# A two-layer vision tower: the last stage's loop over 32 token tiles written out, gather offsets read from the table of places

**Profile.** How to read it: one execution, slowest core, us unless ns; L and a number is a source line. 1 busy time by engine, 2 the same in 40 slices (tenths; PEclk the granted TensorE clock), 3 DMA queues, 4 the chain that set the end, 5 groups by cost and what they waited for, 6 DMA issues and landing times. The chain is left out here.

```text
span 3454.9 us, 58221 instructions
## 1 busy us (share of the span) xinstructions
PE 2932.5 (85%) x18910; PEld 2540.3 (74%) x18926; DVE 2497.9 (72%) x6692; ACT 1513.0 (44%) x4364; POOL 923.5 (27%) x1149
## 2 busy tenths in 40 slices
PE   3776999999999999999958898889885899999920
PEld 3776888888888888888846777777774687878810
DVE  9986777777787887777756877787774736565635
ACT  5533444444444444444435565665564423333302
POOL 0002333333333333333312222222221252122145
PEclk9999999999999999999978999999996999999965
DMA  2212000000000000000010000000004414555545
GB/s 81 86 58 70 9 14 18 18 18 18 18 18 18 18 18 15 18 18 18 16 53 7 25 26 13 26 26 25 14 20 177 133 51 157 202 194 188 183 129 187
DMA packets 129827, 207.60 MB, mean 60 GB/s; under 512 B 75122, under 2 KB 77811, under 8 KB 123539
## 3 DMA queue, kind: packets, MB, share of 16 engines
q1 hardware_dynamic: 115090, 164.74, 14.3%
q0 software_dynamic: 14592, 41.04, 4.4%
HBM read 139.61 MB, written 66.14 MB: 60 GB/s over the span
## 5 line engine op out<-in xcount | busy, mean ns | idle before, releaser
L835 POOL TENSOR_TENSOR turn<-turn 128x256 f32<-128x256 f32 x272 | 200.5, 737 | 795.6 <-DVE turn L900 795.6
L430 PE MATMUL proj<-xTh,wqh 128*128 128x256 f32 x1024 | 298.0, 291 | 0.0
L432 PE MATMUL proj<-xTh,wql 128*128 128x256 f32 x1024 | 289.3, 282 | 0.0
L431 PE MATMUL proj<-xTl,wqh 128*128 128x256 f32 x1024 | 289.2, 282 | 0.0
L430 PE MATMUL acc<-woh,oTh 128*128 128x512 f32 x512 | 226.3, 442 | 41.7 <-DVE oTl L980 37.5
L990 DVE TENSOR_SCALAR prob<-prob,inv 128x128 f32<-128x128 f32 (+1 forms) x512 | 254.1, 536 | 9.1
L971 DVE CUSTOM_DVE_ANT_0 prob<-sc,mask 128x128 f32<-128x128 f32 (+1 forms) x512 | 162.1, 354 | 121.7 <-PE sc L432 120.4
L797 ACT ACTIVATE oTh<-oTp 128x256 fp32r<-128x256 f32 x256 | 98.0, 383 | 346.5 <-PE oTp L432 346.5
L1421 ACT ACTIVATE b_prob<-b_prob,b_mx 128x128 f32<-128x128 f32 (+1 forms) x512 | 227.2, 447 | 33.5 <-DVE b_mx L1599 32.1
L802 ACT ACTIVATE prob<-prob,mx 128x128 f32<-128x128 f32 (+1 forms) x512 | 227.0, 446 | 27.7 <-DVE mx L971 27.7
L840 POOL TENSOR_TENSOR ql<-turn,qh 128x256 fp32r<-128x256 f32 x240 | 176.8, 737 | 133.7 <-ACT qh L773 133.7
(11 more groups left out here) (375 smaller groups left out, 9725.0 us busy)
## 6 DMA issues: line engine op xcount, KB each, us to landing
e_wraw<-in_wexp SPq DMA_DIRECT2D x24, 1536.0 KB
ys<-e_yb SPq DMA_DIRECT2D x23, 1024.0 KB, 4.4
h<-kout SPq DMA_DIRECT2D x16, 512.0 KB, 3.9
xs<-h SPq DMA_DIRECT2D x32, 256.0 KB, 3.0
res<-h SPq DMA_DIRECT2D x32, 256.0 KB, 3.8
h<-res SPq DMA_DIRECT2D x16, 512.0 KB, 2.8
b_x<-h SPq DMA_DIRECT2D x16, 512.0 KB, 4.1
h<-b_y SPq DMA_DIRECT2D x16, 512.0 KB, 3.1
```

Source lines behind the costliest of these rows:

```text
L430: pe.matmul(out, lhs[0], rhs[0], start=start, stop=False)
L431: pe.matmul(out, lhs[0], rhs[1], start=False, stop=False)
L432: return pe.matmul(out, lhs[1], rhs[0], start=False, stop=stop)
L835: pool.tensor_tensor(a, a, b, ALU.add).then_inc(rope_sum, 1)
```

**Starting point.**

| what | us |
|---|---|
| median of 3 runs | 3456.7 |
| lowest and highest | 3455.62, 3457.05 |
| the profiled execution's own time | 3456.71 |
| its span in the trace | 3454.9 |
| combination, GpSimd's first instruction to the end of the span | 3311.39 to 3454.9 |
| GpSimd busy in the whole span | 923.5 (27%) |
| VectorE busy in the whole span | 2497.9 (72%) |
| TensorE busy in the whole span | 2932.5 (85%) |

**Reference program.**

```python
h = _L0_tok_ref(...)
h = _layernorm(h + _L0_attn_ref(h, ...))
h = _layernorm(h + _L0_ffn_ref(h, ...))
h = _layernorm(h + _L1_attn_ref(h, ...))
h = _layernorm(h + _L1_ffn_ref(h, ...))       # the last step

def _L1_ffn_ref(x, ...):
    ...
    topv, topi = jax.lax.top_k(probs, K)                      # K = 2 of E = 8
    topv = topv / jnp.sum(topv, axis=-1, keepdims=True)
    ...
    moe = jnp.einsum('te,ted->td', w_dense, eo)               # eo: every expert's output
    sh = jax.nn.silu(ht @ sw_gate) * (ht @ sw_up) @ sw_down
    return (moe + sh).reshape(b, s, d)
```

**Patch.** In `combine` the copy of a tile's two offsets into a buffer of its own (`pl`) goes, with its semaphore wait and the counter `pool_passed`; the indirect DMA takes its offsets from a column of `place`. The memset of `nhalf` is waited for behind the first eight gathers. The hardware loop is written out on the four engines that work here, so that tile numbers and wait values are constants.

```diff
-    pl = [m.sb(f"f_pl{n}", [P, 2], mybir.dt.uint32) for n in range(NB)]
...
-        with eng.Fori(0, TT // NB - 1) as i:
-            body(i, 0, True)
-            body(i, 1, True)
-        body(TT // NB - 1, 0, False)
-        body(TT // NB - 1, 1, False)
+        for i in range(TT // NB):
+            for half in range(2):
+                body(i, half, i < TT // NB - 1)
...
-        pool.memset(nhalf[:, :], -0.5).then_inc(copied, 1)
-        pool.wait_ge(copied, 1)
+        pool.memset(nhalf[:, :], -0.5).then_inc(nhalf_set, 1)
 
         def gather(t, b):
-            pool.tensor_copy(pl[b][:, :], place[:, :, bass.ds(t, 1)].rearrange("p k o -> p (k o)")).then_inc(copied, 1)
-            pool.wait_ge(copied, t + 2)
-            carry_wait(pool, pool_passed)
             for k in range(2):
-                pool.indirect_dma_start(g[b][k][:, :], None, rows, bass.IndirectOffsetOnAxis(pl[b][:, k:k + 1], 0))\
+                pool.indirect_dma_start(g[b][k][:, :], None, rows, bass.IndirectOffsetOnAxis(place[:, k, t:t + 1], 0))\
                     .then_inc(landed[b // GROUP], 16)
...
         for b in range(NB):
             gather(b, b)
+        pool.wait_ge(nhalf_set, 1)
         groups(pool, body)
```

More of the change, by code:

```diff
@@ L2285, in combine @@
     o = m.sb("f_o", [P, NB, D])
-    copied = m.sem("f_copied")
+    nhalf_set = m.sem("f_nhalf_set")
     dve_passed = m.sem("f_dve_passed")
-    pool_passed = m.sem("f_pool_passed")
     landed = [m.sem(f"f_landed{n}") for n in range(2)]
```

**Effect.** The kernel now needs 0.9% less time.

| | before | after |
|---|---|---|
| median of 3 runs, us | 3456.7 | 3426.94 |
| lowest and highest, us | 3455.62, 3457.05 | 3422.03, 3427.12 |
| profiled execution, us | 3456.71 | 3422.03 |
| span in its trace, us | 3454.9 | 3420.2 |
| combination begins (memset of `nhalf`), us | 3311.39 | 3304.89 |

The ratio is 0.991, with a 95% interval of 0.9888 to 0.9933. The kernel became 29.8 us faster by the medians.

A forecast was written before the change was run, and what follows sets the result against it. GpSimd was taken to bound the combination, with the store's limit barely below; 25 us for copy and wait plus 1 us for the loop made a net saving of 26 us, giving 3430.7 us, range 3425 to 3438.

The forecast's parts named there:

- GpSimd sets the pace of the combination: In the combination, GpSimd was taken as the pacing engine: 64 gathers, 65.0 us busy, 3.49 us a tile before the change.
- Removing the copy and the time behind it saves 25 us: Per tile on GpSimd: copy 0.33 and wait 0.79 go, a plain gap of 0.34 stays; 32 tiles save 25 us.
- The loop, put at 1 us: The hardware loop's own branch and register work in the combination goes, estimated to save 1 us.
- the 0.79 us between copy and gather: Mean GpSimd wait per tile behind the offsets copy, before the first gather; 25.4 us in all, claimed to go with the copy.
- The copy at 0.33 us a tile, 10.5 us: GpSimd's copies of the offsets in the combination, put at 8.4 + 2.1 us in all, 0.33 us a tile.
- A tile at 2.71 us: Predicted GpSimd time per tile in the combination after the change, down from 3.49 us.
- Power and shift at 1.35 us: GpSimd's power and shift in each half of the combination, taken as about 1.35 us beside four tiles.
- the period, predicted at 12.2 us: Time from power to power in the combination: four tiles at 2.71 plus power and shift, down from 15.45 us.
- The store as the next limit, at 11.9 us a period, with a delay to come: Gathers await VectorE's second sum behind the store: 11.9 us a period; stores 1 or 2 us later cost 0.2 or 0.7.
- The way to the other side: Denser gathers delay the store some 8 us, the period passes 15.8 us, the kernel ends at 3465 us; slower had chance 0.02.
- The drain keeps its length: The stretch behind the combination's last gather was claimed to keep its length.

**Why the prediction was right, and where its account of the cost was wrong.**

The change shortened the last stage, the combination of the experts' rows, from 143.5 to 115.3 us, and by the medians the kernel went from 3456.7 to 3426.94 us. The main cause is a pair: GpSimd no longer waits for its own copy of a tile's offsets and then increments a counter before it issues the tile's gathers. With the copy kept, the wait and the counter together were worth 141.8 - 124.1 = 17.7 of the 28.2 us. Piece by piece, 1.7 came from writing out the loop, 15.7 went when the counter behind the wait was taken out, 2.0 more with the wait, and 8.8 with the copy itself (143.5, 141.8, 126.1, 124.1, 115.3 us). Each length is from one trace, and two traces of the changed kernel differ by 0.4 us. The order matters: the counter costs 15.7 us behind the wait, 0.9 us behind a copy that nobody waits for, and 3.3 us where there is no copy.

- **GpSimd sets the pace of the combination: right.** After the change its 64 gathers were idle 19.1 us ahead of them, 18.7 of it plain issue and 0.2 us for VectorE. With the hardware loop put back on the other three engines the stage took 116.7 us, only 1.4 more.
- **Removing the copy and the time behind it saves 25 us: right in size.** The run that wrote out the loop but kept copy, wait and counter took 141.8 us, so these three together were worth 26.5 us. The loop, put at 1 us, was worth 1.7 us: 28.2 us in all where 26 us were forecast. The size came right because the change takes away the whole gap, whatever fills it.
- **Which of them costs: wrong.** The prediction put the 0.79 us between copy and gather down to the wait for the copy and never named the counter. With copy and wait but without the counter the gap was 0.27 us and the stage 126.1 us. So leaving out the counter alone, which has no term in the prediction, saved 15.7 us. The trace's label of that gap, GpSimd's own copy, names the last event that the engine waited for. The chain that ended last, one tile of the kernel before, shows the increment in the same gap (L56 on GpSimd's queue, POOLq):

```profile
3314.84 0.20 POOL f_pl L2315
3315.04 0.02 issue
3315.06 0.02 POOLq L56
3315.08 0.76 issue
3315.84 0.98 POOL f_g L2319
```

- **Why the counter was exposed.** Without a wait the gap ahead of a gather is the same with the counter as without it, 0.30 us behind a gather and 0.15 us behind a copy. With the wait it is 0.81 us with the counter and 0.27 us without. Behind the shift, which itself waits for GpSimd's power, it is 0.55 us with the counter and 0.15 us without. So the increment is worked off while an earlier instruction still runs, unless a wait for GpSimd's own result holds it up. The chain in the kernel with copy and counter but no wait shows this: an increment runs at 3324.92, while a gather is under way (it started at 3324.61 and took 0.99 us) and 0.68 us before the next copy, although each tile's increment stands behind its copy in the program.

```profile
3324.61 0.23 POOL f_g L2315
3324.84 0.08 issue
3324.92 0.02 POOLq L56
3324.93 0.66 issue
3325.60 0.20 POOL f_spare L2312
```

What fills the 0.76 us behind the increment is left open: its own record is 17 ns long. No run put another instruction in its place, so it is not shown whether the increment itself is dear or whether the gather behind it is only then taken up. The Trainium skill, "GPSIMD Engine Reference", section "2.1 Instruction dispatch", says that completion gates what waits on the instruction's semaphore and does not hold back the next Pool instruction; the 0.15 us behind a copy that nobody waits for, against 0.27 us behind one that is waited for, are in line with it.

- **The copy at 0.33 us a tile, 10.5 us: near in sum, for another reason.** Put back without a wait it cost 8.8 us. While VectorE was idle a tile with it took 2.56 us instead of 2.50. Most of the rest came beside VectorE's sums: in that run the copies took 10.3 us, up to 0.66 us each where 0.19 us is usual, and the gathers 67.9 us, where the changed kernel has 63.3 us.
- **A tile at 2.71 us: a little too dear.** It was 2.57 us, because the plain gap is 0.30 us and not the mean of 0.34 taken from the kernel before, and a gather takes 0.988 instead of 1.016 us. Over 32 tiles this is 4.5 us.
- **Power and shift at 1.35 us: too cheap.** From the start of a power to the next gather it was 3361.60 - 3359.79 = 1.81 us. The power now begins while VectorE still sums, and it takes 1.39 us there, against 1.05 us where VectorE has no sum running. The two errors nearly cancel in the period, predicted at 12.2 us and measured at 11.93 us.
- **The store as the next limit, at 11.9 us a period, with a delay to come: the delay did not come.** The DMA share rose to 0.79 (0.82 was expected), but the median landing of the stores was 5.0 us where it had been 5.6, and the gathers waited 0.2 us in all for the sum behind the store. That limit is close all the same: the sum ended 1.3 us ahead of the gathers that need it in three halves and 0.3 us ahead in the fourth. The way to the other side, a store that lands 8 us later and an end at 3465 us, did not come either. Its 3465 us does not follow from its own period of 15.8 us: against 15.45 us that adds about 2 us in six periods and at most 8 us in the drain, and the denser gathers save 10.3 us ahead of the first power, as measured.
- **The drain keeps its length: right.** It was 24.5 us behind the sixth power where it had been 24.0.
- **What no step spoke of: the stages ahead vary from execution to execution.** The combination began between 3304.85 and 3311.39 us in the traces, and the same changed kernel began it at 3304.89 and 3307.85 us. In the two traces first compared the difference lies in the second layer's attention block, where the mean granted TensorE clock was higher after:

Windows of the kernel before:

```profile
1750.00:1900.00 150.00, 98.78 (x612) 76.67 (x613) 85.80 (x260) 63.21 (x179) 23.73 (x21) 0.76 0.11 34
2600.00:2700.00 100.00, 64.03 (x334) 45.38 (x332) 57.22 (x159) 53.51 (x141) 14.39 (x22) 0.75 0.51 187
```

Windows of the kernel after:

```profile
1750.00:1900.00 150.00, 97.49 (x637) 75.72 (x639) 88.84 (x273) 64.25 (x183) 24.84 (x24) 0.81 0.10 34
2600.00:2700.00 100.00, 61.92 (x348) 40.80 (x346) 61.67 (x174) 55.63 (x146) 16.03 (x22) 0.83 0.55 202
```

The columns are span, busy time of PE, PEld, DVE, ACT and POOL, granted clock, DMA share and GB/s. Ahead of the first of them TensorE had been busy 94 to 96 of every 100 us at the full clock; in it, it was busy 98.78 and 97.49 of 150 us. In both kernels TensorE works these stretches partly at the lower of its two clock levels (1.2 of 2.4 GHz), and in the trace of after a smaller part of them. The clock was not forced in any run, so that it makes the whole difference is not shown. About 1.6 us of the 29.8 us between the medians is left for it; run once more beside the kernel before, the changed kernel was by medians 3452.14 - 3424.11 = 28.0 us faster, which is about the stage's gain alone.

**What to carry to other kernels.**

On an engine that paces a stage, look at what stands between a wait for its own result and its next instruction: here a semaphore increment in that place cost 15.7 us in 32 tiles, while the same increment without the wait ahead of it cost 0.9 to 3.3 us. A gap that a trace puts down to a copy is not yet the price of the copy or of its wait; leaving out one piece at a time showed 15.7 us for a counter that nobody read, and then 2.0 us for the wait. And where a table already lies in SBUF in the form in which a gather wants its offsets, reading a column of it in place saves the copy.

**What the runs showed of the hardware that was not expected.**

- The price of a self-increment on GpSimd depends on a wait ahead of it: 0.81 - 0.27 = 0.54 us behind one, nothing that the gap shows behind a running gather (0.30 us with and without it). Its own record is 17 ns behind the wait and, with the copy but no wait, without it.
- GpSimd is often, but not always, lengthened beside VectorE's sums, which have two operands in SBUF. In the changed kernel the gather at 3358.30, wholly beside a second sum, took 1.47 us where 0.95 us is usual, and one at 3377.30, wholly beside a first sum, took 1.34 us. But the gather at 3394.73, wholly beside a second sum, and those at 3352.03 and 3353.28, beside a first sum (3351.33 to 3354.08), took 0.95 us each. Powers beside a sum took about 1.4 us instead of 1.05, and copies of the kernel before 0.35 to 0.55 us instead of 0.19. Here too there are exceptions: with the copy put back alone a power at 3407.32, beside a first sum, took 1.01 us, and with copy and counter a copy at 3349.51, beside a second sum, took 0.19 us. VectorE's second sums kept their 0.743 to 0.752 us each. The Trainium skill, "SBUF — State Buffer", section "Who interferes with whom", says that a VectorE instruction with two inputs in SBUF contends with a GpSimd instruction that reads SBUF; the powers of the changed kernel and the copies of the kernel before agree, the gathers only in part, and the two exceptions not. What decides it is left open.
- An indirect DMA took its offsets from a column of a 128 x 2 x 32 table at the same price as from a buffer of two columns: with VectorE idle 0.95 us in both, and 0.97 to 0.98 us right behind a copy in both.
